# Two heads share a 32-row cell of the turned attention sums: 256 columns and two turns back in place of 512 and four

**Trace summary.** How to read it: one execution, slowest core, us unless ns; L and a number is a source line. 1 busy time by engine, 2 the same in 40 slices (tenths; PEclk the granted TensorE clock), 3 DMA queues, 4 the chain that set the end, 5 groups by cost and what they waited for, 6 DMA issues and landing times. The chain is left out here.

```text
span 7322.5 us, 188667 instructions
## 1 busy us (share of the span) xinstructions
PE 6027.4 (82%) x79720; PEld 4365.9 (60%) x79720; DVE 4776.0 (65%) x16855; ACT 2871.3 (39%) x4943; POOL 1028.3 (14%) x922
## 2 busy tenths in 40 slices
PE   4454568888889788888799799899898998998997
PEld 3343446666666577777677466566566565565665
DVE  6777964544558766666544686676675775775865
ACT  2221124444433411111111256456455554664563
POOL 1113522212110200000000210110110111011101
PEclk7666778998989755555699899989999999999998
DMA  1000000000000000000000000000000000000000
GB/s 34 1 0 3 1 30 1 1 1 1 1 5 2 6 3 3 3 3 3 25 1 1 20 2 2 11 2 2 11 2 7 6 2 7 6 2 11 2 2 15
DMA packets 61208, 44.47 MB, mean 6 GB/s; under 512 B 22521, under 2 KB 56125, under 8 KB 60227
## 3 DMA queue, kind: packets, MB, share of 16 engines
q1 hardware_dynamic: 51817, 26.98, 1.4%
q10 hardware_dynamic: 8538, 5.27, 0.2%
HBM read 30.14 MB, written 2.10 MB: 4 GB/s over the span
## 5 line engine op out<-in xcount | busy, mean ns | idle before, releaser
L268 DVE TENSOR_REDUCE peak<-ps 128x8 f32<-128x1024 f32 (+1 forms) x832 | 817.0, 1024 | 231.8 <-PE ps L190 230.8
L310 ACT ACTIVATE e<-ps,H_lowT_s 128x1024 f32<-128x1024 f32 x384 | 407.0, 1111 | 246.9 <-PE ps L214 246.9
L310 ACT ACTIVATE e<-ps,H_lowT_c 77x1024 f32<-77x1024 f32 x384 | 405.5, 1105 | 247.1 <-PE ps L214 247.1
L228 PEld LDWEIGHTS ps<-e,H_vt 128*32 128x32 f32 (+1 forms) x12288 | 318.7, 111 | 255.1 <-ACT e L310 140.4
L228 PE MATMUL ps<-e,H_vt 128*32 128x128 f32 (+1 forms) x12288 | 431.2, 281 | 23.9 <-DVE xs L288 17.7
L2475 POOL TENSOR_TENSOR H_rstd<-H_veps,neghalf 128x4 f32<-128x4 f32 (+1 forms) x148 | 162.3, 1096 | 1967.6 <-DVE H_veps L2471 1967.6
L214 PE MATMUL ps<-H_qr,H_km 32*128 32x128 f32 (+1 forms) x12288 | 432.0, 276 | 0.0
L214 PEld LDWEIGHTS ps<-H_qr,H_km 32*128 32x128 f32 (+1 forms) x12288 | 408.7, 170 | 14.9 <-issue 1.7
L190 PE MATMUL ps<-H_km,H_qr 32*128 32x512 f32 (+1 forms) x3072 | 400.1, 542 | 0.0
L2166 ACT ACTIVATE F_rz<-F_gsum 128x32 f32<-128x32 f32 x256 | 58.8, 230 | 822.1 <-DVE F_gsum L2111 822.1
L318 ACT ACTIVATE oT<-ps 128x512 f32<-128x512 f32 x416 | 248.5, 597 | 312.3 <-PE ps L228 306.9
(11 more groups left out here) (633 smaller groups left out, 13944.9 us busy)
## 6 DMA issues: line engine op xcount, KB each, us to landing
H_f<-in_L_xcond_f_w SPq DMA_DIRECT2D x12, 256.0 KB
H_nw<-in_L_xcond_n_w SPq DMA_DIRECT2D x21, 128.0 KB, 2.1
A_cond<-in_cond ACTq DMA_DIRECT2D x1, 2048.0 KB, 13.4
G_w<-in_L_ffn_w SPq DMA_DIRECT2D x8, 256.0 KB
G_w<-in_L_ffn_w ACTq DMA_DIRECT2D x8, 256.0 KB, 8.0
out_x<-x_all SPq DMA_DIRECT2D x1, 2048.0 KB, 8.7
ctx_rows<-in_ctx SPq DMA_DIRECT2D x1, 1232.0 KB
D_wq<-in_L_xcond_attn_wq SPq DMA_DIRECT2D x2, 512.0 KB
```

The costliest lines, as they stand in the source:

```text
L228: last = nc.tensor.matmul(ps[PAD_COLS * s:PAD_COLS * (s + 1), FLAT, r * S:(r + 1) * S], vt_of(u)[0:keys, QUAD * r + s, :], e[0:keys, half, ...
L268: last = nc.vector.tensor_reduce(peak[:, HL * half:HL * (half + 1)], view, AX.X, ALU.max, negate=True)
L310: nc.scalar.activation(e[0:keys, half, :], ps[0:keys, AGAIN[half]:AGAIN[half] + 2, :].rearrange("p b t -> p (b t)"), ACT.Exp, bias=low(u) ...
```

**Starting point.**

| | us |
|---|---|
| median of three runs | 7321.23 |
| the three runs | 7305.08, 7321.23, 7329.25 |
| span of the profiled execution | 7322.5 |
| TensorE matmul busy | 6027.4 (82%) |
| VectorE busy | 4776.0 (65%) |
| ScalarE busy | 2871.3 (39%) |
| GpSimd busy | 1028.3 (14%) |
| mean granted TensorE clock | 0.845 of full |

**Task.**

```
def _attn(q, k, v, mask):                       # H = 16 heads, HD = 8
    scores = jnp.einsum('bqhd,bkhd->bhqk', q, k) / np.float32(np.sqrt(HD))
    scores = jnp.where(mask[:, None, None, :], jnp.float32(-jnp.inf), scores)
    w = jax.nn.softmax(scores, axis=-1)
    return jnp.einsum('bhqk,bkhd->bqhd', w, v)
```

**Modification.** Two heads now share a cell of 32 rows: the even head has its 8 values and the 1 in columns 0 to 8 of the padded tile, the odd head in columns 16 to 24. The second matmul of a pair adds to the first one's 32 rows, so 16 heads take 2 x 128 columns. The number of matmuls in `values` stays 16 for an item; `flatten` copies 256 columns, `flip` turns two blocks, `norm` reads with a step of 16. GpSimd fills the tile with four small memsets once for each stage, and spreads the values with two copies of half the heads.

```
@@ values, flip
-                for c in range(2):
-                    r = 2 * half + c
-                    for s in range(QUAD):
-                        last = nc.tensor.matmul(ps[PAD_COLS * s:PAD_COLS * (s + 1), FLAT, r * S:(r + 1) * S], vt_of(u)[0:keys, QUAD * r + s, :],
-                                                e[0:keys, half, (QUAD * c + s) * S:(QUAD * c + s + 1) * S], start=True, stop=True,
-                                                skip_group_check=True)
+                for x in range(2):
+                    for c in range(QUAD):
+                        i = 2 * c + x
+                        last = nc.tensor.matmul(ps[PAD_COLS * c:PAD_COLS * (c + 1), FLAT, half * S:(half + 1) * S], vt_of(u)[0:keys, HL * half + i, :],
+                                                e[0:keys, half, i * S:(i + 1) * S], start=(x == 0), stop=(x == 1), skip_group_check=True)
...
-                for r in range(QUAD):
-                    last = nc.tensor.transpose(ps[:, FLAT, r * S:(r + 1) * S], oT[:, r * S:(r + 1) * S], ident[:, :])
+                for half in range(2):
+                    last = nc.tensor.transpose(ps[:, FLAT, half * S:(half + 1) * S], oT[:, half * S:(half + 1) * S], ident[:, :])
@@ norm
-                p = ps[:, FLAT, :].rearrange("p (h d) -> p h d", d=PAD_COLS)
+                p = ps[:, FLAT, 0:2 * S].rearrange("p (h d) -> p h d", d=PAD_COLS // 2)
@@ flatten
-                nc.scalar.activation(oT[:], ps[:, FLAT, :], ACT.Copy).then_inc(sem["o_read"], 1)
+                nc.scalar.activation(oT[:, 0:2 * S], ps[:, FLAT, 0:2 * S], ACT.Copy).then_inc(sem["o_read"], 1)
@@ new
+        def in_cell(t, x):
+
+            return t.rearrange("p u (m x) (c y) -> p u m x c y", x=2, c=2)[:, :, :, x, x, :]
@@ GpSimd, in both stages: the fill, and the spread of a group
-                        nc.gpsimd.memset(vt[:, :, :, :, HD:HP], 1.0)
+                        for b in range(2):
+                            for x in range(2):
+                                nc.gpsimd.memset(in_cell(vt[:, b], x)[:, :, :, HD:HP], 1.0)
...
-                                nc.gpsimd.tensor_copy(vt[0:n, g % 2, :, :, 0:HD],
-                                                      values_all[0:n, group(g), :].rearrange("p u (h d) -> p u h d", d=HD)).then_inc(sem["spread"], 1)
+                                for x in range(2):
+                                    last = nc.gpsimd.tensor_copy(in_cell(vt[0:n, g % 2], x)[:, :, :, 0:HD],
+                                                                 values_all[0:n, group(g), :].rearrange("p u (m x d) -> p u m x d", x=2, d=HD)[:, :, :, x, :])
+                                last.then_inc(sem["spread"], 1)
```

More of the change, by code:

```diff
@@ L1801, in _ @@
                                 pool.wait_ge(sem["pv_done"], 2 * U * (g - 1))
-                            nc.gpsimd.tensor_copy(vt[:, g % 2, :, :, 0:HD],
-                                                  vr[:, g * U:(g + 1) * U, :].rearrange("p u (h d) -> p u h d", d=HD)).then_inc(sem["spread"], 1)
+                            for x in range(2):
+                                last = nc.gpsimd.tensor_copy(in_cell(vt[:, g % 2], x)[:, :, :, 0:HD],
+                                                             vr[:, g * U:(g + 1) * U, :].rearrange("p u (m x d) -> p u m x d", x=2, d=HD)[:, :, :, x, :])
+                            last.then_inc(sem["spread"], 1)
                 rest()
```

**Effect.** Change in run time: +0.78%.

| | kernel before | changed kernel |
|---|---|---|
| median, us | 7325.22 (7305.08 to 7329.25, 4 runs) | 7373.65 (7357.68 to 7384.81, 4 runs) |
| ratio to before | | 1.0078, 95% interval 1.0061 to 1.0094 |
| span of the profiled execution, us | 7322.5 | 7355.9 |
| mean granted TensorE clock of that execution | 0.845 | 0.838 |

The account below looks back on a forecast made before the run. The prediction took a loop of ScalarE's exponentials, then TensorE's scores, values, outputs and next `again`, without the flip, as the bound. Only the attentions' last items gained, 0.55 us times 13, about 7 us: 7321 - 7 = 7314 us, range 7275 to 7336 us.

Parts of the forecast that it names:

- The flip is not on the loop of the steady run: In the steady run of an attention, two fewer turns (at most half of 0.66 us) only lengthen TensorE's idle gap.
- The last item of each attention gains 0.55 us, 7 us in all: Last item of each attention, nothing hiding it: 0.22 us from the copy, at most 0.33 us from turns, times 13.
- The shorter copy, the pairing of the values and the split GpSimd copy cost nothing: Copy to SBUF ends about a microsecond early; values keep 16 matmuls an item; GpSimd's second copy has groups of slack.
- The clock stays as it is, since the steady stretches stand at full clock with gaps in them: TensorE's clock in steady stretches: full with gaps already there, so a loss of clock got little weight.
- the way to a slower end: TensorE at half clock 20 us more in each of 12 stage H attentions, 35% loss: 84 us; slower 0.16.

**Why the prediction was wrong: the missing turns kept the clock low.**

The main cause: TensorE ran at 1.2 GHz for 41.0 us at the start of five of six cross-attentions in place of one, since its flip had two turns fewer in the first items there. Each such stretch costs 10.5 to 12.4 us, and in the traced executions the cross-attentions together became 45.3 us longer, while the median rose by 48.4 us, from 7325.22 to 7373.65 us (ratio 1.0078, 1.0061 to 1.0094).

**The flip is not on the loop of the steady run.** Right. The prediction said that TensorE flips while ScalarE computes exponentials, and then stands idle, so that shorter flips only lengthen the idle time. After the change that time was 0.58 us and not 0.37 us in a cross-attention, the items stayed 4.95 us apart, and the six self-attentions have 969.7 us from their first to their last copy in both kernels. In the changed kernel, with four turns put back everywhere, the time is the same as with four turns in 48 items of 416 (7315.83 and 7313.78 us, both 1.0003 of the kernel before).

**The last item of each attention gains 0.55 us, 7 us in all.** Right in kind, a little too large. From the start of the copy to the end of the division the last item went from 1.92 to 1.49 us: 0.43 us, or 5.6 us over 13 attentions, taking them all as the one that was read. The copy gave its 0.22 us; the two turns gave 0.22 us and not 0.33 (0.66 to 0.44 us).

**The shorter copy, the pairing of the values and the split GpSimd copy cost nothing.** Right for the three together: with four turns back and all three in place the kernel takes 7315.83 us, ratio 1.0003, so none of the loss is theirs. One by one it is open. The short copy alone, in the kernel before, is a gain (7294.19 us, ratio 0.9977). The 21.6 us between these two kernels are not explained; they differ in the pairing, the order of the values, the split GpSimd copy and the way in which the division reads the sums, and their stretches of low clock add up to 314 and 238 us after the start of the six layers (stage H).

**The clock stays as it is, since the steady stretches stand at full clock with gaps in them.** This is the step that failed: the sum put the clock's change at nothing, and it cost 45.3 us. The prediction named the mechanism as the way to a slower end, with 84 us, and gave slower only 0.16. It judged by the steady run. There the clock indeed stays up: in a steady stretch of layer 1 the changed kernel is at full clock with TensorE busy 17.66 of 20 us, against 18.53 of 20 before. But what was at stake is the way back once the clock has fallen, and it falls in both kernels at the start of nearly every cross-attention, while the pipeline fills. At half clock the kernel before leaves TensorE no gap: in its one long stretch it was busy for 15.00 of 15 us, and mask rows followed one another without a wait. With two turns fewer a wait for the exponentials opens (0.15 us in the row below), and the item gets no faster for it: in both kernels two flips are 6.87 us apart where no output piece (a matmul of the output projection) lies between. Timeline at half clock, the kernel before:

```profile
4918.87 1.11 PE L236 MATMUL ps<-ident,oT 128*128 128x128 f32 x4
...
4920.02 0.61 PE L174 MATMUL ps<-H_low_c,ones_b 1*128 1x308 bf16 x4
...
4925.74 1.11 PE L236 MATMUL ps<-ident,oT 128*128 128x128 f32 x4
```

and the changed kernel:

```profile
4407.53 0.69 PE L235 MATMUL ps<-ident,oT 128*128 128x128 f32 x2
...
4414.40 0.69 PE L235 MATMUL ps<-ident,oT 128*128 128x128 f32 x2
...
4415.72 0.44 PE L174 MATMUL ps<-H_low_c,ones_b 1*128 1x308 bf16 x2 [0.15 <-ACT e L309]
```

That gap is what the missing turns leave, but it is not shown to be what holds the clock down, since the kernel before had one stretch of 41.0 us too, with no gap in the 15 us of it that are given above.

That the turns are the cause was shown from both sides. With two turns taken out of the kernel before, its long copy and unpaired heads kept and the division reading the two turned blocks twice, the whole loss is there (7370.97 us, ratio 1.0073); put back into the changed kernel in the first eight items of each cross-attention alone, they undo it (7313.78 us, ratio 1.0003), and two matmuls of constants there do the same (7311.35 us, ratio 0.9996).

Where the fall happens to lie against the items has a part too, and the traces of the seven kernels let it be set apart. The clock most often fell 8.9 to 9.7 us before the first copy of a cross-attention. After each of the 20 such falls with four turns, or two and the filler, it was back after 13.7 us; after each of the ten with two turns, after 41.0 us. Of falls that lay 5.4 to 7.7 us before that copy, five with four turns were over after 10.2 us and one (layer 2 of the kernel before, 7.7 us) lasted 41.0 us, and the one with two turns lasted 37.5 us. So the turns decide at a like place of the fall; why a stretch takes one of these lengths stays open, and so does whether it is the work of the turns that counts or the 0.2 to 0.4 us by which they put off the division, as an idle wait in their place was not tried.

**The size of that way.** The prediction took 20 us more at half clock in each of 12 attentions, at a loss of 35%. The profiled execution shows about 27 us more (13.7 to 41.0 us) and more per stretch, 10.5 to 12.4 us in place of 20 x 0.35 = 7; but only in cross-attentions, and in four more of them than before. At the start of the self-attentions the stretches lasted 10.2 us at most, in both kernels. The kernel before had one long stretch too, in the very cross-attention from which the prediction read its half-clock rows, and the other five starts, which were back after 10.2 to 13.7 us, were not set beside it. That comparison would have shown short and long stretches side by side in one kernel, and so a term of some 11 us a piece that the change could move.

The Trainium skill says in "TensorE: Matmul & The Clock Gate", section "Part 1: The HAM clock gate (the "warmup" mystery)", that the low clock is the default and that activity releases it. The runs agree in direction: filler work brought the clock back earlier. They also show that the release can fail for long with hardly a gap: in the changed kernel for 26.70 us, of which TensorE was busy 26.25, and in the kernel before for 15 us without any gap. There the measurement decides.

**What to carry to other kernels.**

Work of TensorE that is off the critical path can still help to bring its clock back. Before taking such work away, look in the trace for every place where the granted clock falls, compare how long it stays low there from one repetition to the next, and see whether the work to be removed is part of what runs in those items. Where it is, take it away elsewhere and keep it, or a matmul of constants, in the items after a fall.

**What the runs showed of the hardware.**

- The share of time in which TensorE is busy does not tell its clock. It stayed at 2.4 GHz with 17.66 of 20 us busy, and at 1.2 GHz with 26.25 of 26.70 us busy, in the changed kernel and in the same attention; in the kernel before it stayed at 1.2 GHz with 15.00 of 15 us busy.
- Nearly the same fall of the clock, 2.1 and 2.5 us after the warming matmuls, was followed by 13.7 us at half clock with four turns in an item, and by 41.0 us with two. Over all seven traces, falls 8.9 to 9.7 us before the first copy gave 13.7 us in 20 of 20 cases with four turns or a filler, and 41.0 us in ten of ten with two. The stretches at that place came in few lengths: 3.4, 10.2, 13.7, 37.5 and 41.0 us over the seven profiled kernels.
- Two bf16 matmuls of 256 columns in 48 items, 96 of some 79,000 matmul instructions, moved the whole program by 0.8% (from 1.0078 to 0.9996 of the kernel before).
